# A two-layer rotated feed-forward kernel: four clips, two gates and an addition on GpSimd, swapped chunks loaded by halves, new orders

**Profile.** How to read it: one execution, slowest core, us unless ns; L and a number is a source line. 1 busy time by engine, 2 the same in 40 slices (tenths; PEclk the granted TensorE clock), 3 DMA queues, 4 the chain that set the end, 5 groups by cost and what they waited for, 6 DMA issues and landing times.

```text
span 146.8 us, 2860 instructions
## 1 busy us (share of the span) xinstructions
PE 108.0 (74%) x730; PEld 73.4 (50%) x742; DVE 134.1 (91%) x284; ACT 126.9 (86%) x188; POOL 120.0 (82%) x167
## 2 busy tenths in 40 slices
PE   1010106698996999998999989999998979867742
PEld 1010106246772766585674854777875646533431
DVE  1599999979999999999999989999999998999782
ACT  4699999999999889998998989989899778697850
POOL 0374998997999999999999978999999989955430
PEclk9999999999999999999999999999999999996899
DMA  3999999910033132324233331133010101001102
GB/s 84 372 401 382 370 410 360 360 34 0 2 147 93 52 128 90 107 112 136 78 123 96 143 89 56 71 130 93 2 36 0 40 0 36 19 21 38 36 2 71
DMA packets 15760, 17.69 MB, mean 121 GB/s; under 512 B 1536, under 2 KB 12544, under 8 KB 15744
## 3 DMA queue, kind: packets, MB, share of 16 engines
q1 hardware_dynamic: 15664, 17.51, 34.9%
q10 hardware_dynamic: 80, 0.00, 0.0%
HBM read 13.31 MB, written 4.19 MB: 119 GB/s over the span
## 4 chain that ended last, share of the span: by engine, by line
POOL 28%; issue 12%; PE 11%; DVE 6%; POOLq 1%; DVEq 0%
PE bank L1136 5%; POOL hw_both L553 5%; POOL hw_both L573 3%; PE bank L1131 2%; POOL nd L452 2%; POOL nd L420 2%; POOL own L403 2%; POOL nd L428 2%; PE had_pair L1141 1%; POOL stage L384 1%; PE had_pair L1180 1%; POOL dprod L444 1%; DVE nd L1539 1%; POOL s L483 1%; POOL sF L483 1%
## 5 line engine op out<-in xcount | busy, mean ns | idle before, releaser
L1547 DVE TENSOR_TENSOR_SCAN nd<-rate_ps,nd 128x256 f32<-128x256 f32 x32 | 20.5, 669 | 0.0
L1141 PE MATMUL had_pair<-const_sb,hC 128*128 128x128 f32 x128 | 17.2, 279 | 0.3 <-DMA hC<-swap 0.2
L1141 PEld LDWEIGHTS had_pair<-const_sb,hC 128*128 128x128 f32 x128 | 15.8, 191 | 2.3 <-issue 0.9
L553 POOL TENSOR_TENSOR hw_both<-h_both,lnw_sb 128x512 f32<-128x512 f32 x12 | 15.3, 1278 | 0.4 <-DVE h_both L1803 0.3
L1180 PE MATMUL had_pair<-hT,const_sb 128*128 128x512 f32 x24 | 12.7, 612 | 0.2 <-ACT qF L844 0.2
L911 ACT ACTIVATE sg<-bank,s 128x512 f32<-128x512 f32 x16 | 10.9, 688 | 2.2 <-issue 1.6
L1669 DVE SCALAR_TENSOR_TENSOR h<-bank,s,sg 128x512 f32<-128x512 f32 x16 | 11.6, 727 | 1.0 <-PE bank L1136 0.8
L1587 DVE RECIPROCAL rate_ps<-dprod 128x256 f32<-128x256 f32 x7 | 12.2, 1747 | 0.3 <-POOL dprod L444 0.3
L813 ACT ACTIVATE sg<-bank,s 128x512 f32<-128x512 f32 x16 | 11.0, 687 | 1.1 <-issue 0.7
L1803 DVE SCALAR_TENSOR_TENSOR h_both<-bank,s,sg 128x512 f32<-128x512 f32 x16 | 11.8, 739 | 0.0
L1127 PE MATMUL bank<-wsum,ones 128*128 128x1 f32 x12 | 2.5, 278 | 12.2 <-ACT wu L777 6.1
(11 more groups left out here) (158 smaller groups left out, 384.0 us busy)
## 6 DMA issues: line engine op xcount, KB each, us to landing
swap<-hB SPq DMA_DIRECT2D x12, 256.0 KB, 2.0
hC<-swap SPq DMA_DIRECT2D x48, 64.0 KB, 2.4
stage<-w0g_dram SPq DMA_DIRECT2D x1, 1024.0 KB, 5.6
stage<-w0u_dram SPq DMA_DIRECT2D x1, 1024.0 KB, 9.2
stage<-w0d_dram SPq DMA_DIRECT2D x1, 1024.0 KB, 12.7
hw_both<-w1g_dram SPq DMA_DIRECT2D x1, 1024.0 KB, 14.1
h_both<-w1u_dram SPq DMA_DIRECT2D x1, 1024.0 KB, 11.6
x_pl<-x_dram SPq DMA_DIRECT2D x1, 1024.0 KB, 13.9
```

Of the source, the lines that this page charges most:

```text
L553: TT(hw[t % 2][:, cols(j)], h1[t % 2][:, cols(j)], lnw_sb[:, cols(j)], ALU.mult).then_inc(hw_set[j], 1)
L1141: last = MM(dst[:, g * P:(g + 1) * P], src[:, HB * j + g, :], matrix, start=True, stop=True)
L1547: nc.vector.tensor_tensor_scan(rows, decay[:, l, kk, b:b + 1].to_broadcast([P, T]), rows, 0.0, ALU.mult, ALU.add).then_inc(back_set[m], 1)
```

**Starting point.**

| what | before |
|---|---|
| time, median of 3 runs (range) | 148.72 us (147.7 to 148.89) |
| profiled execution, its own time | 148.54 us |
| its span | 146.8 us |
| VectorE (DVE) busy | 134.1 us, 91% |
| ScalarE (ACT) busy | 126.9 us, 86% |
| GpSimd (POOL) busy | 120.0 us, 82% |
| TensorE (PE) busy | 108.0 us, 74% |
| HBM read, written | 13.31 MB, 4.19 MB |

**Computes.**

```python
def cond(r, k, w, u, time_emb):              # k = v = fside
    tf = sigmoid(sum(time_emb, -1))
    decay = exp(-exp(w)) * (0.5 + 0.5 * tf)
    ek = exp(minimum(k, 30)); ekv = ek * k
    nf, df = scan(decay, ekv), scan(decay, ek)              # forward in time
    nb, db = scan(decay, ekv, reverse), scan(decay, ek, reverse)
    euk = exp(minimum(u + k, 30))
    num, den = nf + nb - ekv + euk * k, df + db - ek + euk
    return sigmoid(r) * num / maximum(den, 1e-8) * (0.8 + 0.2 * tf)

# layer 0: Q is 8-bit rounding by token, T the ternary weights, H the Hadamard transform
c = cond(x, fside, w0, u0, cond_512)
h = silu(Q(H(c)) @ T(w0g)) * (Q(H(c)) @ T(w0u))
x = x + Q(H(h)) @ T(w0d)
# layer 1
c = cond(x, fside, w1, u1, cond_512)
h = silu(Q(c) @ T(w1g)) * (Q(c) @ T(w1u))
x = x + Q(rms_norm(h) * ln) @ T(w1d)
```

**Patch.**

- The clips of the exponentials of the first batch (one of ek, one for each layer's own term) and of the other three batches in layer 1 are done by GpSimd.
- The two halves of the gate of tile 7 in layer 0, and the addition of tile 5 to x in layer 0, are done in two steps: ScalarE copies the matmul result out of its bank, scaled; GpSimd multiplies or adds.
- The eight loads of a tile's swapped chunks wait for and follow the stores half by half. Semaphores of halves are merged.
- Code for leaving out the butterfly ahead of the first rotation is added, with an empty list of batches: no batch uses it.
- The lists of all engines and the turns of the banks are written anew; in them a product with values, roundings, quantisations, products of denominators, products with the norm's weights, cuts, one copy and many small token scales change engine.

The diff, cut to its core (the lists of ScalarE and TensorE and the turns of the banks are left out):

```diff
@@ -42,24 +42,30 @@
 
 X_BY_VECTOR = ()
 
+UNSPLIT = ()
+
+GATED_BY_POOL = (((7, 0), (7, 1)), ())
+ADDED_BY_POOL = ((5,), ())
+
 SWAPPED = (1, 2, 3, 4, 5, 6)
 
 HALVED = (7,)
 
-SCALED_BY_POOL = {"in0": (3, 7), "F": (0, 4, 5, 6, 7), "in1": (0, 1, 2, 3, 5, 6, 7), "H": (0, 1, 3, 5), "facH": (1, 6)}
+SCALED_BY_POOL = {"in0": (5, 6), "F": (4, 5, 6), "in1": (2, 5, 6, 7), "H": (0, 2, 5, 6), "facH": (1, 3, 4, 6)}
...
@@ -317,15 +348,16 @@
             def store_chunks(t, j):
                 n = SWAPPED.index(t)
                 sp.wait_ge(hB_set[j], t + 1)
-                sp.dma_start(swap[n][:, HB * j:HB * (j + 1), :], half(hB[t % 2], j)).then_inc(swap_out[n % 2], 16)
-
-            def load_swapped(t):
+                sp.dma_start(swap[n][:, HB * j:HB * (j + 1), :], half(hB[t % 2], j)).then_inc(swap_out[j], 16)
+
+
+            def load_swapped(t, j):
                 n = SWAPPED.index(t)
-                sp.wait_ge(swap_out[n % 2], 32 * (n // 2 + 1))
+                sp.wait_ge(swap_out[j], 16 * (n + 1))
                 if t >= 1:
                     sp.wait_ge(f_ready[0], t)
                     sp.wait_ge(f_ready[1], t)
-                for g in range(IK):
+                for g in range(HB * j, HB * (j + 1)):
                     sp.dma_start(hC[JG * g:JG * (g + 1)], swap[n].rearrange("(c i) g t -> g i c t", c=IK)[g]).then_inc(swap_in, 16)
 
             def write_out(t):
...
@@ -349,22 +381,28 @@
             load_weight(5)
             store_chunks(1, 0)
             store_chunks(1, 1)
-            load_swapped(1)
+            load_swapped(1, 0)
+            load_swapped(1, 1)
             store_chunks(2, 0)
             store_chunks(2, 1)
-            load_swapped(2)
+            load_swapped(2, 0)
+            load_swapped(2, 1)
...
@@ -552,18 +592,47 @@
                     pool.wait_ge(t4_ready, t - 1)
                 TT(hw[t % 2][:, cols(j)], h1[t % 2][:, cols(j)], lnw_sb[:, cols(j)], ALU.mult).then_inc(hw_set[j], 1)
 
+            def gated(l, t, j):
+                made = (h0_set, h1_set)[l][j]
+                pool.wait_ge((silu0_set, silu1_set)[l][j], t + 1)
+                pool.wait_ge(up_set[l][j], gates_below(l, t, j) + 1)
+                if t >= 1 and (t - 1, j) not in GATED_BY_POOL[l]:
+                    pool.wait_ge(made, t)
+                h = (h0, h1)[l][t % 2][:, cols(j)]
+                TT(h, h, (sg0, sg1)[l][:, cols(j)], ALU.mult).then_inc(made, 1)
+
+            def add_layer(l, t):
+                made = (x1_set, out_set)[l]
+                if l == 0:
+                    pool.wait_ge(x_in, 16)
+                pool.wait_ge(y_set[l], len(added_below(l, t)) + 1)
+                if t >= 1 and t - 1 not in ADDED_BY_POOL[l]:
+                    pool.wait_ge(made, t)
+                TT(x_pl[:, t, :], x_pl[:, t, :], scaled_y[l][:], ALU.add).then_inc(made, 1)
+
+            def clip_ek(n):
+                pool.wait_ge(ek_exp, n + 1)
+                if n:
+                    pool.wait_ge(ek_clip, n)
+                TS(ek_pl[:, :, part[n]], ek_pl[:, :, part[n]], EXP30, 0.0, ALU.min, ALU.max).then_inc(ek_clip, 1)
+
+            def clip_own(l, n):
+                pool.wait_ge(xk_exp[l], CK * (n + 1))
+                if n:
+                    pool.wait_ge(own_clip[l], n)
+                TS(xk_pl[l][:, :, part[n]], xk_pl[l][:, :, part[n]], EXP30, 0.0, ALU.min, ALU.max).then_inc(own_clip[l], 1)
+
             def inverse_rms(t):
...
@@ -577,7 +646,9 @@
                 TS(hw[t % 2][:, cols(j)], hw[t % 2][:, cols(j)], sH[t % 2][:, 7:8], MAGIC16, ALU.mult, ALU.add).then_inc(qH_half[j], 1)
 
             pool.wait_ge(cst_set, 6)
+            clip_ek(0)
             times_v(0)
+            clip_own(0, 0)
             cut(0, 0, 0)
             cut(0, 0, 1)
             own_v(0, 0)
@@ -586,147 +657,148 @@
             scale_x(0)
             times_v(1)
             weight_round(1)
+            own_v(0, 1)
             cut(0, 1, 1)
             times_v(2)
+            scale_x(1)
             add_den(0, 1)
-            scale_x(1)
+            dequant_in0(0)
             floor_den(0, 1)
-            dequant_in0(0)
-            den_product(0, 1)
             cross(0, 1)
+            own_v(0, 2)
             with_x(1)
             dequant_in0(1)
+            weight_round(2)
+            butterfly(1)
+            add_den(0, 2)
             times_v(3)
-            own_v(0, 2)
-            butterfly(1)
-            weight_round(2)
-            add_den(0, 2)
             floor_den(0, 2)
-            den_product(0, 2)
+            scale_x(2)
             add_num(0, 2)
-            scale_x(2)
+            dequant_in0(2)
             cross(0, 2)
-            dequant_in0(2)
+            clip_own(1, 0)
             with_x(2)
-            scale_rotated(0)
+            own_v(1, 0)
+            weight_round(3)
             mix0(2)
             butterfly(2)
...
+            add_num(1, 2)
+            cross(1, 2)
+            scale_normed(0)
+            dequant_in1(1)
+            quantise_in1(1)
+            dequant_rotated(4)
+            gated(0, 7, 0)
+            quantise_normed(0)
+            dequant_normed(0)
+            gated(0, 7, 1)
             scale_in1(2)
-            add_num(1, 2)
-            dequant_in1(1)
...
+            def up_scaled(l, t, j):
+                act.wait_ge((dq0_set, dq1_set)[l], t + 1)
+                act.wait_ge((u0_ready, u1_ready)[l][j], t + 1)
+                if l == 0 and t >= 2:
+                    act.wait_ge(t1_ready[j], t - 1)
+                if l == 1 and t < 2:
+                    act.wait_ge(w_made[4], W_TERNARY)
+                if l == 1 and t >= 2:
+                    act.wait_ge(sq_set, t - 1)
+                    act.wait_ge(hw_set[j], t - 1)
+                AT((h0, h1)[l][t % 2][:, cols(j)], ps_of(f"u{l}", t, j)[:], ACT.Copy, scale=(s0, s1)[l][t % 2][:, 4:5]
+                   ).then_inc(up_set[l][j], 1)
+
+            def y_scaled(l, t):
+                act.wait_ge((y0_ready, y1_ready)[l], t + 1)
+                act.wait_ge((dqF_set, dqH_set)[l], t + 1)
+                if below := added_below(l, t):
+                    act.wait_ge((x1_set, out_set)[l], below[-1] + 1)
+                AT(scaled_y[l][:], ps_of(f"y{l}", t)[:, 0:C], ACT.Copy, scale=(sF[t % 2][:, 3:4], sH[t % 2][:, 6:7])[l]
+                   ).then_inc(y_set[l], 1)
...
             set_constants()
             cond_sum()
-            clip_ek(0)
             time_factor()
             decays()
             scan_gains()
+            forward(0, 0, 1, DEN)
             forward(0, 0, 0, DEN)
             forward(0, 0, 0, NUM)
-            forward(0, 0, 1, DEN)
             forward(0, 0, 1, NUM)
-            clip_own(0, 0)
             backward(0, 0, 0, NUM)
             backward(0, 0, 0, DEN)
             backward(0, 0, 1, DEN)
             add_den(0, 0)
+            clip_ek(1)
+            floor_den(0, 0)
             clip_own(0, 1)
-            floor_den(0, 0)
-            clip_ek(1)
             weight_scale(0)
             backward(0, 0, 1, NUM)
             invert(0, 0)
+            add_num(0, 0)
             amplitudes()
-            add_num(0, 0)
+            cross(0, 0)
+            forward(0, 1, 1, DEN)
             weight_scale(1)
-            cross(0, 0)
             forward(0, 1, 0, DEN)
-            forward(0, 1, 1, DEN)
             with_x(0)
-            forward(0, 1, 1, NUM)
             forward(0, 1, 0, NUM)
             mix(0, 0)
+            forward(0, 1, 1, NUM)
             butterfly(0)
-            own_v(0, 1)
             backward(0, 1, 0, DEN)
+            forward(0, 2, 1, DEN)
+            forward(0, 2, 0, DEN)
             max_in0(0)
             backward(0, 1, 1, DEN)
+            weight_scale(2)
+            scale_in0(0)
+            invert_in0(0)
+            forward(0, 2, 1, NUM)
             max_in0(1)
-            scale_in0(0)
-            forward(0, 2, 0, DEN)
-            invert_in0(0)
             backward(0, 1, 0, NUM)
+            round_in0(0)
             backward(0, 1, 1, NUM)
             scale_in0(1)
             invert_in0(1)
-            round_in0(0)
             add_num(0, 1)
-            forward(0, 2, 1, DEN)
-            weight_scale(2)
-            forward(0, 2, 1, NUM)
+            den_product(0, 1)
+            forward(0, 2, 0, NUM)
             gated0(0, 0)
+            invert(0, 1)
             round_in0(1)
-            invert(0, 1)
-            forward(0, 2, 0, NUM)
...
-            forward(1, 3, 0, NUM)
-            backward(1, 2, 1, NUM)
-            gated0(7, 0)
-            invert(1, 2)
-            gated0(7, 1)
+            forward(1, 3, 0, DEN)
...
             condition1(4)
-            add_layer0(5)
-            round_in1(3)
...
-            gated1(5, 1)
+            round_in1(6)
             condition1(7)
-            times_ln(5, 1)
             max_in1(7)
             max_normed(5)
+            invert_in1(7)
             gated1(6, 0)
...
             add_layer1(4)
-            times_ln(6, 0)
+            times_ln(6, 1)
```

(244 more changed lines are left out.)

455 lines of the change are left out of this document (214 added, 241 removed), and 23 rows, old and new, of the table BANKS.

**Estimate beforehand.** The prediction took VectorE to bound the kernel nearly everywhere. 148.7 us less 1.6 us of early VectorE work gave 147.1, and a little more for the reordering 147.0 us, range 145.0 to 149.2.

**Effect.** New time over old: 1.0137, so slower.

| what | before | after |
|---|---|---|
| time, median of 6 runs side by side (range) | 148.62 us (147.7 to 149.24) | 150.67 us (149.93 to 151.5) |
| ratio to before, 95% interval | 1 | 1.0137 [1.0103, 1.017] |
| profiled execution, its own time | 148.54 us | 151.18 us |
| its span | 146.8 us | 149.4 us |
| VectorE busy | 134.1 us | 135.3 us |

The account below looks back on a forecast made before the run.

Parts of the forecast that it names:

- VectorE bounds this kernel: Nearly everywhere VectorE is the limit: busy 23.97 of 25 us from 5 to 30, 87.86 of 90 from 30 to 120.
- About 1.6 us less work before 30 us: Before 30 us VectorE loses two clips and a product with the values, gains a product of denominators: about 1.6 us less.
- The 0.4 us for the product of denominators: Before 30 us VectorE gains one product of denominators, at an estimated 0.4 us.
- GpSimd gets the same work there and has the room: Before 30 us GpSimd takes the clips (0.6 us each) and the product (1.3 us), having almost 5 us free.
- The middle gets no shorter, and GpSimd can just hold its 3 us: After 30 us VectorE loses some 5.5 us and gains about the same; GpSimd gets about 3 us more, with 5.5 idle.
- The strongest way to slower: GpSimd bounds the middle, making it 3 us longer, about 150.2 us in all; slower by over 1% was given 0.15.
- The tail adds 0.1 to 0.2 us: In the tail, a chain of single operations, the last quantisation becomes serial on VectorE, costing 0.1 to 0.2 us.

**Why the prediction was wrong.**

**Main cause.** The change made the kernel slower (150.67 us, where 147.0 was forecast) because it moved one product with the values (the own term of batch 1) to GpSimd, into a place where it runs beside VectorE's first butterfly, the addition and the subtraction of two halves ahead of the first rotation. The subtraction then took 1.48 us in place of 0.42, and the butterfly is what the first rotation waits for. Two runs show it from either side. With that product and the neighbouring cut (a scaling between the scans) exchanged on GpSimd, and all the rest of the change kept, the kernel took 148.53 us, 1.0000 of before [0.9963, 1.0037], where the change as made took 1.0137 and, run once more, 1.0079 [1.0046, 1.0112] of it. With that product alone moved in the kernel before, it took 150.2 us, 1.0086 of before [1.005, 1.0123]. The product also makes that cut later, but VectorE waited for no cut there, with the change or with the product alone moved.

**"VectorE bounds this kernel": right.** It stayed busy for 23.91 of the 25 us before 30 us and for 87.23 of the 90 us after that. The runs fit this: what it loses early lasts. With the early lists of after and the later ones of before, the maxima of layer 1 came a nearly constant 0.8 us late.

**"About 1.6 us less work before 30 us": right on paper only.** Paired by name, the calls that went away and those that came leave VectorE 1.9 us less over the whole kernel. The calls that stayed took 3.0 us longer, and VectorE's busy time rose from 134.1 to 135.3 us. The sum took the price of each call as its own, when it also hangs on what the other engine does at that moment. The 0.4 us for the product of denominators, for which the prediction showed no row, was right where it ran undisturbed (0.42 us); the second such product took 1.07 beside GpSimd in one execution and 0.43 in another. A clip did not give its time either: from VectorE's first scan to its first sum of denominators it took 4.91 us before and 4.93 after, though a clip of 0.40 us had left that stretch, because VectorE now waited 0.33 us there for GpSimd's cut and 0.17 for a product of GpSimd's, where it had waited 0.27.

**"GpSimd gets the same work there and has the room": the step that failed.** GpSimd did have the time: it was idle for almost 5 of those 25 us, and its busy time there did not even rise (19.41 us after, 20.19 before). But it had no place beside the butterfly. The prediction put what a call costs on its neighbour at nothing. With that product alone moved in the kernel before, VectorE lost a call of 1.02 us and its butterfly took 1.11 us longer, and the cost fell on the chain to the first tile. The trace of the kernel before held a warning of it. This product took 1.10 us on VectorE (a sum of the same shape took 0.69), with GpSimd's cut and a product of GpSimd's of 1.70 us beside it (1.26 us elsewhere), and the cut, which also ran beside the butterfly, took 1.21 us (about 0.7 elsewhere). Calls were already longer where the two engines met.

**"The middle gets no shorter, and GpSimd can just hold its 3 us": right.** GpSimd's busy time from 30 to 120 us went from 84.45 to 85.30 us; the 3 us do not show in that stretch, and over the whole span it rose by 2.7 us. The strongest way to slower, GpSimd as the bound of the middle, gave a figure near the measured time (150.2 us) by the wrong road, which is luck. With the two calls exchanged GpSimd was busier still, 86.12 us, and the kernel was no slower than before. With the gates and the addition back on VectorE it stayed slow, at 1.0155 of before [1.0089, 1.022].

**"The tail adds 0.1 to 0.2 us": right, and something else came on top.** The two half quantisations in a row took 0.88 us where one took 0.49. From tile 7's maxima in layer 1 to the last addition it took 4.88 us before and, with the product and the cut exchanged, 5.00. In the profiled execution of the kernel after the last product took 1.89 us in place of 1.05, under a granted clock of 0.50, the 1.2 GHz level. The last addition of the kernel after waits for it:

```profile
144.85 1.89 PE L1318 MATMUL bank<-wd,qHT 128*128 128x256 bf16 x8
146.78 0.48 DVE L1965 SCALAR_TENSOR_TENSOR x_pl<-bank,sH,x_pl 128x256 f32<-128x256 f32 x1 [1.56 <-PE bank L1318]
```

The same end of the kernel with the two calls exchanged:

```profile
142.93 1.05 PE L1318 MATMUL bank<-wd,qHT 128*128 128x256 bf16 x8 [0.32 <-DVE qHT L1863]
144.02 0.48 DVE L1965 SCALAR_TENSOR_TENSOR x_pl<-bank,sH,x_pl 128x256 f32<-128x256 f32 x1 [0.81 <-PE bank L1318]
```

So 0.8 us of the difference between the profiled executions of these two is the clock at the end. It is not the cause of the loss by itself: with the gates back on VectorE the last product took 1.05 us, and the kernel was slow all the same.

**What stays open.** The lag that the collision leaves is 0.7 to 0.8 us, but the kernel as changed lost 2.05 us in the first comparison and 1.25 in the second. In both of its profiled executions the last product ran at the 1.2 GHz level, 0.84 us longer; so it did with that one product moved in the kernel before, and not with the gates back on VectorE. Whether the lag brings this about was not tried. With the exchange the change is worth nothing (1.0000), although VectorE should have gained 2.5 us there (8.16 us gone, 5.63 new). Its other calls took 2.1 us longer in that trace: 0.40 in a clip, 0.26 in a product with x, and some 0.1 each in many small operations, so that its busy time fell by 0.4 us only, to 133.7. Which neighbours make the small ones longer was not tried. The lag of the kernel after also swings from tile to tile (0.8 to 3.7 us at the rotated tiles); its order in the middle differs from the one before, and what the order alone is worth was not separated.

**What to carry to other kernels.**

Before you move a call to an engine with idle time, look in the timeline at what the other engine does in that slot: if VectorE reads two tensors of SBUF there and the moved call reads SBUF too, the move can cost as much as it saves, and it costs it on whichever call loses. Idle share is not room. The sign that the price is paid is a call that nobody touched and whose mean has grown (422 to 944 ns here), with a least that has not. And a cheap cure is the order of two calls of the helping engine: the exchange brought the whole 0.8 to 1.4% back.

**What the runs showed of the hardware.**

- **VectorE and GpSimd shut each other out.** VectorE's subtraction of two SBUF operands (128x256, float32) ended only 0.28 us behind GpSimd's product of two SBUF operands (128x512), which had started first: it took 1.48 to 1.53 us in the five traces where they met, 0.41 to 0.43 in the three where they did not. The Trainium skill, page "SBUF — State Buffer", section "Who interferes with whom", says that a VectorE instruction with two SBUF inputs contends with a GpSimd instruction that reads SBUF. The trace agrees.
- **Who loses differs.** Beside GpSimd's cut (one tensor and a column of factors) the butterfly kept its 0.74 to 0.76 us, and the cut took 1.00 to 1.21 us in place of about 0.7. A product of denominators on VectorE took 1.07 us where GpSimd's sum had started 0.48 us ahead of it, and 0.43 where it started 0.10 us ahead of the sum, which then took 1.47 us in place of 1.27.
- **The scans were not touched.** VectorE's scans (128x256) took 0.62 to 0.69 us in all eight traces, whatever GpSimd did beside them; in these lines one of their two tensors is rate_ps, which lies in PSUM.
- **TensorE reaches its full clock at different times.** A pair of 128x512 matmuls took 1.06 us early and 0.59 later. The page of the profile prints a granted clock of 1.00 for the whole stretch, but it also prints that where the trace has no clock record, and the first record, at 1.00 (the 2.4 GHz level), begins at 30.32 us in the kernel with the two calls exchanged and at 37.86 and 33.58 us in two executions of the kernel after. The short times start there. From 28 to 30 us TensorE was busy for 2.00 us in the first of these and for 1.43 and 1.55 in the other two; why these two rose 4.3 us apart is not shown. Their matmuls, the slower execution first:

```profile
33.91 1.89 PE L1227 MATMUL bank<-wg,q0T 128*128 128x512 bf16 x4 [0.39 <-DVE q0T L1767]
36.45 1.06 PE L1227 MATMUL bank<-wu,q0T 128*128 128x512 bf16 x2
38.46 0.59 PE L1227 MATMUL bank<-wu,q0T 128*128 128x512 bf16 x2
```

```profile
33.79 1.04 PE L1227 MATMUL bank<-wg,q0T 128*128 128x512 bf16 x4 [0.39 <-DVE q0T L1767]
35.10 0.59 PE L1227 MATMUL bank<-wu,q0T 128*128 128x512 bf16 x2
```

The maximum of the first rotated tile came at 46.77 us in the one and at 45.13 in the other: 1.6 us between two executions of one program. In the first of them the product of denominators just ahead of it also took 0.64 us longer. At the maximum of tile 6 in layer 1, near the end, 1.2 us of it were left (136.14 and 134.97).

- **The clock falls at different places.** The granted clock drops to 0.50 near the end in each of these: in the kernel before from 134 to 136 us, in the kernel after in the last chain, where the last addition waits for TensorE. Ahead of it TensorE was busy for 0.80 of the 2 us from 129 to 131 in the kernel before, and for 1.51 of the 4 us from 139 to 143 in the kernel after. With the product and the cut exchanged it was busy for 0.62 of the 2 us from 138 to 140, and the clock stayed at 1.00 until its last product was done.

```profile
134.00:136.00 2.00, 2.00 (x5) 0.65 (x5) 1.77 (x5) 1.45 (x2) 0.70 (x2) 0.50 0.01 4
```

```profile
145.00:146.00 1.00, 1.00 (x6) 0.71 (x5) 0.22 (x1) 0.00 (x0) 0.00 (x0) 0.50 0.39 131
```
